# Two orders of work on TensorE in a stacked attention kernel: the causal slots, and the step of the local-attention stacks

## The chip, the cores and the metric

The kernel runs on one core of a Trainium2 chip. The metric is the device time of one execution in microseconds; three executions of the kernel before give a median of 4287.77 us (4284.89 to 4290.74). All data that the kernel computes with are f32, but for two mask operands in bf16.

## The reference, cut to what matters

The program is a chain of eight stages on a residual stream x of 4 x 512 tokens with 128 features; each stage adds its result to x and reads the layer-normed x: causal attention (`attn_a`), a stack of local-attention layers (`ffn0`), channel attention, the same stack again (`ffn1`), window attention, a mixture of experts, time attention, and the experts again. Two of them are touched.

- Causal attention: 16 heads of 64 features. q, k, v of one pair of heads by 128 x 128 products, logits with a causal mask, softmax, values, output product.
- The local-attention stack, twice with the same weights: 6 layers. In each, 16 heads of 64 features; q and k are normed to length one, rotated by position; each window of 32 queries looks at 64 keys (its own window and the one before); softmax; values; output product added to x. Then layer norm, a product to 2 x 341 features, `a * gelu(gate)`, and a product back, added to x.

## The kernel before, in words

**The stack** (`ffn_stack`). A superstep `s` is one layer of one of the 4 sequences, so 24 supersteps per stack; each has 4 steps `k` = 0 to 3, one per tile of 128 tokens. Each engine executes a list of its own, written out by hand step by step; semaphores join the lists, and an engine waits in place when its next instruction's semaphores are not there. The work is staggered: in step n, tile n is projected and rotated (front), tile n-1 gets its logits (attend), tile n-2 its probabilities turned and its values weighed (out), and tile n-3 its output product (add). TensorE's list in a step before (lines 709 to 798): `project` 0, 1 (L647); `turn` 0 (L657, transposes of q); the output product (L739); `turn` 1 (of k); `project` 2, 3; `scores` (a mask product L666 in tiles of 64 rows, then 128 products L676 in tiles of 64 rows x 32 columns); `turn_probs` (L684); `project_v` (L652); `weigh_values` (128 products L695 in tiles of 64 x 64). The second half of a layer (centre L756, mean of squares L765, `gate` L702, `up` L707, `down` L790, one sequence at a time over 512 tokens) is spread over the steps of the next supersteps: one or two groups per step.

The PSUM tiles tie the engines: `ps_f` holds the four projections in turn, so `project` 2, 3 wait for VectorE to have rotated the first two (`rotated`), and `project_v` for the second two; the next step's `project` 0 waits for ScalarE's copy of v (`v_ready`); `ps_t` holds the transposes and the weighed values, each copied out by ScalarE (qT L591, kT L598, probsT L618, oT L583). VectorE multiplies by the tables (L453, L458), sums squares (L465), takes the row maximum and the difference, sums. GpSimd (POOL) adds the two parts of the rotation (L413), norms q and k (L419) and the probabilities (L426).

SP issues all DMAs in order. Once a tile's v is copied out, `spread` rearranges it by 8 or 10 DMAs (1 MB in all) for `weigh_values` two steps on. Weights follow in the same queue: 1.5 MB of projection weights (`load_qkv`) behind the spread of k = 0, `load_o` (0.5 MB) behind that of k = 1, `load_mlp` (W1 and W2, 0.5 MB) behind that of k = 2.

**Causal attention** (`causal_attention`). One step per pair of heads (8) and sequence (4); each has 4 slots, t = 0 to 3, one per query tile, with t + 1 key tiles. TensorE's list in slot t (L1048 to L1066 are the projections and the output product): `scores` (for both heads L1003, tiles of 64 rows, then the causal mask L1006 in bf16 on the full array); `turn` of slot t-2 (L1015); `weigh_values` of slot t-3 (L1028, tiles of 64 columns); then one of the products for q, k, v or the output, on the full array. ScalarE does in each slot `copy_pT` (t-2), then `exp` (t), and in slot 2 the copy of the weighed values (L988), for which `weigh_values` of the next slot 3 waits (`o_ready`).

**Window attention** is not touched, but its TensorE list (L1624 to L1662) has the longest runs of small products, and the prediction reads it.

```python
                if t.out:
                    wait(pe, pT_ready, o + 1)
                    wait_spread(pe, s if k >= 2 else s - 1, (k + 2) % TPB)
                    weigh_values(p)
```

## Time and profile before

| | us |
|---|---|
| median of three executions | 4287.77 |
| profiled execution, device time | 4297.24 |
| its span, first to last instruction | 4295.5 |
| TensorE busy | 4040.7 (94%) |
| VectorE busy | 2977.1 (69%) |
| ScalarE busy | 2691.3 (63%) |
| GpSimd busy | 2202.9 (51%) |
| causal attention, from 28 to 460 us | 432 |
| first stack, from 467 to 2043 us | 1576 |
| second stack, from 2200 to 3730 us | 1530 |
| window attention, within 3770 to 3975 us | 205 |

In the timelines below a row is a group of like instructions in order of time; PE is the matmul, PEld the weight load. The duration of a PE row includes the modelled end of its last matmul, so the start of one row to the start of the next is the better measure of what a group costs. "[0.86 <-issue]" is idle time ahead of the row in which the engine waited for no semaphore that the profile shows.

### The profile page before, as it was taken

Reading aid. Unit: us, or ns where it says so; the run is one execution under the profiler, and the core shown is the slowest. Engines: PE = TensorE matmul, PEld = TensorE weight load, DVE = VectorE, ACT = ScalarE, POOL = GpSimd, SP = SyncE. Lnnn points to the kernel's source line nnn. Section 1 sums busy time; section 2 is a strip of 40 time slices with the busy share of each in tenths; the row PEclk is TensorE's granted clock in tenths of the full one; section 3 lists DMA queues with packets and bytes.
Section 4 is the critical chain, followed back from the end, with each engine's and each line's share of the span. In section 5 each row is a group of like instructions: output and inputs, shape, how many; then the busy total and the mean of one; then the engine's idle time right before and its main releaser. Section 6 shows DMA issues by size and latency. Waiting matters only on the chain. (4 is left out here: it accounts for less than half of the span.)

```text
span 4295.5 us, 162956 instructions
## 1 busy us (share of the span) xinstructions
PE 4040.7 (94%) x70368; PEld 2714.7 (63%) x70368; DVE 2977.1 (69%) x4823; ACT 2691.3 (63%) x4781; POOL 2202.9 (51%) x1306
## 2 busy tenths in 40 slices
PE   7999799999999999999679999999999999977959
PEld 4666466666666666666456666666666666656746
DVE  5666677777777777777467777777777777655444
ACT  5666567666666676676356666666666766634343
POOL 1000466666666666666066666666666666521313
PEclk9999899999999999999789999999999999988979
DMA  1000244434343443443034434443434434200000
GB/s 58 23 22 19 75 112 109 106 106 114 97 113 98 113 108 98 112 108 91 8 103 103 118 103 104 107 113 100 111 100 110 109 97 114 72 6 4 1 4 11
DMA packets 234223, 352.15 MB, mean 82 GB/s; under 512 B 35776, under 2 KB 116272, under 8 KB 227376
## 3 DMA queue, kind: packets, MB, share of 16 engines
q1 hardware_dynamic: 233520, 341.82, 30.0%
q8 instruction: 558, 9.14, 0.9%
q14 instruction: 145, 1.19, 0.1%
HBM read 139.30 MB, written 1.05 MB: 33 GB/s over the span
## 5 line engine op out<-in xcount | busy, mean ns | idle before, releaser
L413 POOL TENSOR_TENSOR ffn_qk<-ffn_cos_part,ffn_sin_part 128x1024 f32<-128x1024 f32 x384 | 904.2, 2355 | 345.9 <-DVE ffn_sin_part L458 345.9
L419 POOL TENSOR_TENSOR ffn_qk<-ffn_qk,ffn_norms 128x1024 f32<-128x1024 f32 x384 | 730.6, 1903 | 315.6 <-ACT ffn_norms L569 307.6
L453 DVE TENSOR_TENSOR ffn_cos_part<-ffn_ps_f,all_table 128x1024 f32<-128x1024 f32 x384 | 470.0, 1224 | 527.9 <-ACT ffn_squares L558 527.9
L647 PE MATMUL ffn_ps_f<-ffn_w_qk,ffn_R 128*128 128x512 f32 x1536 | 751.6, 612 | 11.3 <-DVE ffn_sin_part L458 6.9
L426 POOL TENSOR_TENSOR ffn_probs<-ffn_probs,ffn_inv_sum 128x1024 f32<-128x1024 f32 x192 | 365.3, 1903 | 459.6 <-DVE ffn_inv_sum L495 459.6
L558 ACT ACTIVATE ffn_squares<-ffn_ps_f 128x512 f32<-128x512 f32 x768 | 451.5, 598 | 83.8 <-PE ffn_ps_f L647 83.2
L458 DVE TENSOR_TENSOR ffn_sin_part<-ffn_ps_f,all_table 128x512 f32<-128x512 f32 x768 | 490.4, 680 | 0.0
L695 PEld LDWEIGHTS ffn_ps_t<-ffn_probsT,ffn_values 64*64 64x64 f32 x24576 | 376.2, 135 | 146.1 <-issue 106.6
L465 DVE TENSOR_REDUCE ffn_sum_sq<-ffn_squares 128x16 f32<-128x1024 f32 x384 | 463.6, 1207 | 0.0
L657 PEld LDWEIGHTS ffn_ps_t<-all_ident,ffn_qk 128*128 128x128 f32 x3072 | 350.8, 141 | 145.4 <-issue 142.3
L657 PE MATMUL ffn_ps_t<-all_ident,ffn_qk 128*128 128x128 f32 x3072 | 399.9, 273 | 29.3 <-ACT ffn_oT L583 24.5
L647 PEld LDWEIGHTS ffn_ps_f<-ffn_w_qk,ffn_R 128*128 128x128 f32 x1536 | 263.5, 191 | 213.8 <-issue 186.8
L695 PE MATMUL ffn_ps_t<-ffn_probsT,ffn_values 64*64 64x32 f32 x24576 | 397.8, 220 | 0.5 <-issue 0.4
L490 DVE TENSOR_REDUCE ffn_row_sum<-ffn_probs 128x16 f32<-128x1024 f32 x192 | 234.2, 1220 | 234.0 <-ACT ffn_probs L632 234.0
L652 PE MATMUL ffn_ps_f<-ffn_w_v,ffn_R 128*128 128x512 f32 x768 | 366.1, 599 | 11.8 <-DVE ffn_sin_part L458 11.7
L739 PE MATMUL ffn_ps_m<-ffn_oT,ffn_w_o 128*128 128x128 f32 x3072 | 374.8, 275 | 1.0 <-ACT ffn_oT L583 0.8
L739 PEld LDWEIGHTS ffn_ps_m<-ffn_oT,ffn_w_o 128*128 128x128 f32 x3072 | 358.1, 192 | 3.2 <-ACT ffn_oT L583 3.2
L618 ACT ACTIVATE ffn_probsT<-ffn_ps_t 128x1024 f32<-128x1024 f32 x192 | 195.7, 1019 | 262.6 <-PE ffn_ps_t L684 262.6
L598 ACT ACTIVATE ffn_kT<-ffn_ps_t 128x1024 f32<-128x1024 f32 x192 | 196.5, 1023 | 241.1 <-PE ffn_ps_t L657 240.6
L676 PE MATMUL ffn_ps_s<-ffn_kT,ffn_qT 64*32 64x64 f32 x24576 | 291.9, 225 | 10.2 <-issue 9.6
L676 PEld LDWEIGHTS ffn_ps_s<-ffn_kT,ffn_qT 64*32 64x32 f32 x24576 | 256.2, 105 | 58.3 <-issue 58.0
L628 ACT ACTIVATE ffn_v_rows<-ffn_ps_f 128x1024 f32<-128x1024 f32 x192 | 194.9, 1015 | 115.8 <-PE ffn_ps_f L652 115.5
(356 smaller groups left out, 6532.4 us busy)
## 6 DMA issues: line engine op xcount, KB each, us to landing
...
```

What stands on the lines that cost most here:

```text
L413: pool.tensor_tensor(qk[:, g, :], cos_part[:, :], sin_part[:, :], ALU.add).then_inc(summed, 1)
L419: pool.tensor_tensor(view, view, norms[:, g, :].unsqueeze(2).to_broadcast([P, HEADS, DH]), ALU.mult).then_inc(qk_ready, 1)
L453: dve.tensor_tensor(cos_part[:, :].rearrange("p (h e) -> p h e", e=DH), ps_f[:, :].rearrange("p (h e) -> p h e", e=DH), cos, ALU.mult)
L458: last = dve.tensor_tensor(out[:, :, half, :], src[:, :, 1 - half, :], sin, ALU.mult)
L465: dve.tensor_reduce(sum_sq[:, g, :], squares[:, :, :].rearrange("p b (h e) -> p (b h) e", e=DH), AX.X, ALU.add).then_inc(sumsq_ready, 1)
L558: act.activation(squares[:, c % 2, :], ps_f[:, 512 * (c % 2):512 * (c % 2) + 512], ACT.Square).then_inc(squared, 1)
L647: pe.matmul(ps_f[:, 512 * (c % 2):512 * (c % 2) + 512], R[:, s % B, P * k:P * k + P], w_qk[:, s % 2, 512 * c:512 * c + 512], start=True, s ...
L652: pe.matmul(ps_f[:, 512 * u:512 * u + 512], R[:, s % B, P * k:P * k + P], cols, start=True, stop=True).then_inc(v_full, 1)
L657: last = pe.transpose(ps_t[:, P * c:P * c + P], qk[:, g, P * c:P * c + P], ident[:, :])
L676: last = pe.matmul(bank[q, h, SEEN * c:SEEN * c + SEEN], qT[rows, c, q], keys, start=False, stop=(c == PAIRS - 1), tile_position=(DH * h, ...
L695: last = pe.matmul(ps_t[DH * h:DH * h + DH, at:at + WINDOW], values[rows, p, w, cols], probsT[rows, h, j, WINDOW * w:WINDOW * w + WINDOW], ...
L739: last = pe.matmul(ps_m[1][:, 0:P], w_o[:, c, :], oT[:, c, :], start=(c == 0), stop=(c == PAIRS - 1))
```

## The change

Nothing is computed differently; instructions are moved, and one kind is split.

**Causal slots.** The mask is now written first (`mask`, with `start=True`), at the end of the slot ahead, behind the products of the full array. `scores` then accumulates on it and is split in two column ranges: the 128 columns under the mask, then the others. `weigh_values` comes ahead of `turn`. A slot reads: scores, weigh_values, turn, full-array product, mask of the next slot.

**The step of the stack.** TensorE's list in a step is now: project 0, 1; turn 0; a first part of the second half of a layer (k = 0: up 0, 1; k = 1: down 0, 1; k = 2: down 2 and centre; k = 3: gate 0, 1); turn 1; project 2, 3; turn_probs; a second part (k = 0: up 2; k = 2: mean; k = 3: gate 2); scores; weigh_values; project_v; the output product, now of tile n-2 instead of n-3. The lists of the other engines follow: VectorE adds the output first in the next step, ScalarE copies oT in the same step behind the copy of probsT, and ahead of the second `rnorm` and the copy of v; the gelu of all three chunks is in k = 3, and the first `rnorm` of that step stands behind it. GpSimd adds the bias of the layer norm at the end of k = 2. SP loads W1 and W2 ahead of the spread of k = 2 instead of behind it, with W1 on an earlier condition.

The diff of SP's and TensorE's lists (the moves on the other engines are those told above):

```diff
@@ -237,9 +239,8 @@
                 self.i, self.a, self.o, self.w, self.p = n, n - 1, n - 2, n - 3, k % 2
                 self.front, self.attend, self.out, self.add = (0 <= n - lag < STEPS for lag in range(4))
-                self.m = s - 1 if k == 3 else s - 2
-                self.mlp = 0 <= self.m < SUPER
-                self.ws = s if k == 3 else s - 1
+                self.m, self.d = s - 1, s - 2
+                self.early, self.late = (0 <= q < SUPER for q in (s - 1, s - 2))
         TAIL = 2
@@ -283,8 +284,9 @@
                 sp.dma_start(w_o[:, :, :], dram["Wo"][l].rearrange("(c p) d -> p c d", p=P)).then_inc(wo_loaded, 16)
             def load_mlp(l, b):
+                wait(sp, u_full, 3 * (B * l + b))
+                sp.dma_start(w_1[:, :], dram["W1"][l]).then_inc(w12_loaded, 16)
                 wait(sp, down_full, B * l + b)
-                sp.dma_start(w_1[:, :], dram["W1"][l]).then_inc(w12_loaded, 16)
                 sp.dma_start(w_2[:, 0:2, :], dram["W2"][l, 0:256, :].rearrange("(c p) d -> p c d", p=P)).then_inc(w12_loaded, 16)
                 sp.dma_start(w_2[0:FF - 256, 2, :], dram["W2"][l, 256:FF, :]).then_inc(w12_loaded, 16)
@@ -323,11 +325,11 @@
                         load_qkv(l + 1, 0)
                     spread(s, 1)
                     load_o(l, b)
-                    spread(s, 2)
                     if b > 0:
                         load_mlp(l, b - 1)
                     elif not static or l > 0:
                         load_mlp(l - 1, B - 1)
+                    spread(s, 2)
                     spread(s, 3)
...
@@ -706,8 +706,16 @@
                 lo, n = FF_CHUNKS[c]
                 pe.matmul(ps_m[c % 2][0:n, :], w_1[:, lo:lo + n], xn[:, :], start=True, stop=True).then_inc(u_full, 1)
+            def down(d, c):
+                n = FF_CHUNKS[c][1]
+                wait(pe, hid_ready, 3 * d + 3)
+                last = pe.matmul(ps_m[0][:, :], w_2[0:n, c, :], hidden[0:n, c, :], start=(c == 0), stop=(c == 2))
+                if c == 2:
+                    last.then_inc(down_full, 1)
             def step(t):
-                s, k, i, a, o, w, p, m = t.s, t.k, t.i, t.a, t.o, t.w, t.p, t.m
+                s, k, i, a, o, w, p, m, d = t.s, t.k, t.i, t.a, t.o, t.w, t.p, t.m, t.d
                 if t.front:
                     if k == 0:
                         wait(pe, wqkv_loaded, 32 * (s + 1))
@@ -715,30 +723,32 @@
                     wait(pe, v_ready, i)
                     project(s, k, 0)
                     project(s, k, 1)
-                if t.mlp and k == 1:
-                    wait(pe, gelu_ready, 3 * m + 1)
-                    gate(m, 2)
                 if t.attend:
                     wait(pe, qk_ready, 2 * a + 1)
                     wait(pe, o_ready, w + 1 if t.add else 0)
                     turn(0, qT_full)
-                if t.add:
-                    wait(pe, o_ready, w + 1)
-                    wait(pe, x1_ready, w)
-                    if k == 3:
-                        wait(pe, wo_loaded, 16 * (s + 1))
-                    if k == 0 and t.mlp:
-                        wait(pe, mlog_ready, m + 1)
-                    if k == 1 and t.mlp:
-                        wait(pe, gelu_ready, 3 * m + 2)
-                    if k == 2 and t.mlp:
-                        wait(pe, hid_ready, 3 * m + 2)
-                    if k == 3:
-                        wait(pe, x_ready, B + s - 1)
-                    for c in range(PAIRS):
-                        last = pe.matmul(ps_m[1][:, 0:P], w_o[:, c, :], oT[:, c, :], start=(c == 0),
-                                         stop=(c == PAIRS - 1))
-                    last.then_inc(y_full, 1)
+                if t.late and k == 0:
+                    wait(pe, gelu_ready, 3 * d + 3)
+                    up(d, 0)
+                    wait(pe, x1_ready, w + 1 if t.add else STEPS)
+                    up(d, 1)
+                if t.late and k == 1:
+                    down(d, 0)
+                    down(d, 1)
+                if t.late and k == 2:
+                    down(d, 2)
+                if t.early and k == 2:
+                    wait(pe, x1_ready, w + 1)
+                    pe.matmul(ps_m[1][:, :], centre[:, :], R1[:, m % B, 0:S], start=True, stop=True).then_inc(cen_full, 1)
+                if t.early and k == 3:
+                    wait(pe, xn_ready, m + 1)
+                    wait(pe, w12_loaded, 48 * (m + 1))
+                    gate(m, 0)
+                    wait(pe, x1_ready, w + 1 if t.add else STEPS)
+                    gate(m, 1)
                 if t.attend:
                     wait(pe, qk_ready, 2 * a + 2)
                     wait(pe, qT_ready, a + 1)
@@ -747,52 +757,49 @@
                     wait(pe, rotated, 2 * i + 1)
                     project(s, k, 2)
                     project(s, k, 3)
-                if t.mlp and k == 2:
-                    wait(pe, hid_ready, 3 * m + 1)
-                    up(m, 2)
-                if t.mlp and k == 3:
-                    wait(pe, x1_ready, TPB * m + TPB)
-                    wait(pe, hid_ready, 3 * m)
-                    pe.matmul(ps_m[0][:, :], centre[:, :], R1[:, m % B, 0:S], start=True, stop=True).then_inc(cen_full, 1)
+                if t.out:
+                    wait(pe, p_ready, o + 1)
+                    wait(pe, kT_ready, a + 1 if t.attend else STEPS)
+                    turn_probs(o, p)
+                if t.late and k == 0:
+                    wait(pe, hid_ready, 3 * d + 1)
+                    up(d, 2)
+                if t.early and k == 2:
+                    wait(pe, msq_ready, m + 1)
+                    wait(pe, x_ready, B + m)
+                    pe.matmul(ps_m[0][:, :], mean[:, :], squares_m[:, :], start=True, stop=True).then_inc(var_full, 1)
+                if t.early and k == 3:
+                    wait(pe, gelu_ready, 3 * m + 1)
+                    gate(m, 2)
                 if t.attend:
                     wait(pe, kT_ready, a + 1)
                     wait(pe, diff_ready, a)
                     scores(a, (k + 3) % TPB)
-                if t.mlp and k == 3:
-                    wait(pe, msq_ready, m + 1)
-                    wait(pe, x1_ready, w + 1 if t.add else STEPS)
-                    wait(pe, x_ready, B + m)
-                    pe.matmul(ps_m[1][:, :], mean[:, :], squares_m[:, :], start=True, stop=True).then_inc(var_full, 1)
                 if t.out:
-                    wait(pe, p_ready, o + 1)
-                    wait(pe, kT_ready, a + 1 if t.attend else STEPS)
-                    turn_probs(o, p)
-                if t.mlp and k == 0:
-                    wait(pe, xn_ready, m + 1)
-                    wait(pe, w12_loaded, 48 * (m + 1))
-                    gate(m, 0)
-                    wait(pe, x1_ready, w + 1 if t.add else STEPS)
-                    gate(m, 1)
-                if t.mlp and k == 1:
-                    wait(pe, gelu_ready, 3 * m + 3)
-                    up(m, 0)
-                    wait(pe, x1_ready, w + 1 if t.add else STEPS)
-                    up(m, 1)
+                    wait(pe, pT_ready, o + 1)
+                    wait_spread(pe, s if k >= 2 else s - 1, (k + 2) % TPB)
+                    weigh_values(p)
                 if t.front:
                     wait(pe, rotated, 2 * i + 2)
                     project_v(s, k, 0)
                     project_v(s, k, 1)
-                if t.mlp and k == 2:
-                    wait(pe, x1_ready, w + 1 if t.add else STEPS)
-                    for c, (lo, n) in enumerate(FF_CHUNKS):
-                        wait(pe, hid_ready, 3 * m + max(c + 1, 2))
-                        last = pe.matmul(ps_m[1][:, :], w_2[0:n, c, :], hidden[0:n, c, :], start=(c == 0), stop=(c == 2))
-                    last.then_inc(down_full, 1)
                 if t.out:
-                    wait(pe, pT_ready, o + 1)
-                    wait_spread(pe, s if k >= 2 else s - 1, (k + 2) % TPB)
-                    weigh_values(p)
+                    wait(pe, o_ready, o + 1)
+                    wait(pe, x1_ready, o)
+                    if k == 2:
+                        wait(pe, wo_loaded, 16 * (s + 1))
+                    if t.late and k == 0:
+                        wait(pe, hid_ready, 3 * d + 2)
+                    if t.early and k == 2:
+                        wait(pe, xg_ready, m + 1)
+                    if t.early and k == 3:
+                        wait(pe, gelu_ready, 3 * m + 2)
+                    for c in range(PAIRS):
+                        last = pe.matmul(ps_m[1][:, 0:P], w_o[:, c, :], oT[:, c, :], start=(c == 0),
+                                         stop=(c == PAIRS - 1))
+                    last.then_inc(y_full, 1)
                 for e in exits(s, k):
                     wait(pe, x_ready, B + e + 1)
                     wait(pe, v_ready, STEPS)
@@ -992,19 +999,25 @@
         @block.tensor
         def _(pe):
+            def mask(a, t):
+                wait(pe, exp_ready, 2 * (TPB * a + t - 1))
+                for h in range(2):
+                    pe.matmul(ps_s[t % 2][h][:, P * t:P * t + P], identb[:, :], causal[:, :], start=True, stop=False)
             def scores(a, p, t):
-                u = TPB * a + t
                 if t == 0:
                     wait(pe, q_ready, a + 1)
                     wait(pe, k_ready, a + 1)
-                wait(pe, exp_ready, 2 * (u - 1))
-                for h in range(2):
-                    rows = slice(DH * h, DH * h + DH)
-                    pe.matmul(ps_s[t % 2][h][:, 0:cols(t)], qT[rows, p, P * t:P * t + P], kT[rows, p, 0:cols(t)],
-                              start=True, stop=False, tile_position=(DH * h, 0))
-                for h in range(2):
-                    pe.matmul(ps_s[t % 2][h][:, P * t:P * t + P], identb[:, :], causal[:, :], start=False,
-                              stop=True).then_inc(s_full, 1)
+                for lo, hi in [(P * t, cols(t)), (0, P * t)]:
+                    for h in range(2):
+                        if lo < hi:
+                            rows = slice(DH * h, DH * h + DH)
+                            last = pe.matmul(ps_s[t % 2][h][:, lo:hi], qT[rows, p, P * t:P * t + P], kT[rows, p, lo:hi],
+                                             start=False, stop=(lo == 0), tile_position=(DH * h, 0))
+                            if lo == 0:
+                                last.then_inc(s_full, 1)
             def turn(a, t):
                 u = TPB * a + t
@@ -1036,11 +1049,11 @@
                 for t in range(TPB):
                     if s.has(t):
                         scores(a, 1 - p, t)
+                    if s.has(t - 3):
+                        weigh_values(a, 1 - p if t == 3 else p, t - 3)
                     if s.has(t - 2):
                         turn(a, t - 2)
-                    if s.has(t - 3):
-                        weigh_values(a, 1 - p if t == 3 else p, t - 3)
                     if s.front and t == 0:
                         wait(pe, (w_loaded0, w_loaded1)[p], 16 * (i // 2 + 1))
                         wait(pe, v_ready, i)
@@ -1066,6 +1079,8 @@
                             last = pe.matmul(ps_x[:, P * t_:P * t_ + P], oT[:, P * t_:P * t_ + P], w_out[:, p, :],
                                              start=True, stop=True)
                         last.then_inc(z_full, 1)
+                    if s.has(t + 1):
+                        mask(a if t < TPB - 1 else a + 1, (t + 1) % TPB)
             normed.tensor(pe)
             pe.wait_ge(made, 2)
```

## Rows read from the trace of the kernel before

**Rows 1.** Page, parts 1 and 3: busy time, and the queue that brings instructions.
```profile
PE 4040.7 (94%) x70368; PEld 2714.7 (63%) x70368; DVE 2977.1 (69%) x4823; ACT 2691.3 (63%) x4781; POOL 2202.9 (51%) x1306
...
q8 instruction: 558, 9.14, 0.9%
```

**Rows 2.** Stretch and us, busy: PE, PEld, DVE, ACT, POOL; clock, DMA, GB/s.
```profile
28.00:460.00 432.00, 424.03 (x3328) 265.62 (x3328) 273.61 (x757) 267.92 (x837) 9.68 (x26) 1.00 0.08 21
467.00:2043.00 1576.00, 1538.64 (x30066) 1024.41 (x30065) 1182.44 (x1472) 1067.71 (x1716) 1017.21 (x503) 0.99 0.40 105
```

**Rows 3.** Timeline of PE, causal attention: start us, us, line, shapes, count.
```profile
204.33 1.12 PE L1048 MATMUL attn_a_ps_x<-attn_a_YT,attn_a_w_pair 128*128 128x512 f32 x2
205.39 0.70 PE L1003 MATMUL attn_a_ps_s<-attn_a_kT,attn_a_qT 64*128 64x256 f32 x4
206.02 0.29 PE L1006 MATMUL attn_a_ps_s<-attn_a_causal,all_identb 128*128 128x128 bf16 x2
206.14 1.04 PE L1015 MATMUL attn_a_ps_pT<-all_ident,attn_a_probs 128*128 128x128 f32 x8
207.12 0.88 PE L1028 MATMUL attn_a_ps_o<-attn_a_probsT,attn_a_v 128*64 128x128 f32 x12
207.92 1.13 PE L1052 MATMUL attn_a_ps_x<-attn_a_YT,attn_a_w_pair 128*128 128x512 f32 x2
```

**Rows 4.** Timeline of PE, first stack: around the gate of a step k = 1.
```profile
998.37 1.09 PE L702 MATMUL ffn_ps_m<-ffn_xn,ffn_w 128*85 128x512 f32 x2
999.95 1.06 PE L657 MATMUL ffn_ps_t<-all_ident,ffn_qk 128*128 128x128 f32 x8 [0.49 <-ACT ffn_oT L583]
...
1013.51 1.98 PE L647 MATMUL ffn_ps_f<-ffn_w_qk,ffn_R 128*128 128x512 f32 x4
```

**Rows 5.** Timeline of PE, first stack: one step k = 0.
```profile
1046.03 1.98 PE L647 MATMUL ffn_ps_f<-ffn_w_qk,ffn_R 128*128 128x512 f32 x4
...
1051.39 1.88 PE L647 MATMUL ffn_ps_f<-ffn_w_qk,ffn_R 128*128 128x512 f32 x4
1053.20 0.39 PE L666 MATMUL ffn_ps_s<-ffn_mask,ffn_places 64*128 64x512 bf16 x2
1053.52 1.16 PE L676 MATMUL ffn_ps_s<-ffn_kT,ffn_qT 64*32 64x64 f32 x95
1055.38 0.48 PE L676 MATMUL ffn_ps_s<-ffn_kT,ffn_qT 64*32 64x64 f32 x33 [0.70 <-issue]
...
1060.25 2.07 PE L695 MATMUL ffn_ps_t<-ffn_probsT,ffn_values 64*64 64x32 f32 x128
1062.25 1.98 PE L647 MATMUL ffn_ps_f<-ffn_w_qk,ffn_R 128*128 128x512 f32 x4
```

**Rows 6.** Timeline of PE, window attention.
```profile
3927.11 0.99 PE L1646 MATMUL window_ps_s<-window_kT,window_q_quad 32*32 32x96 f32 x64
...
3931.61 0.95 PE L1646 MATMUL window_ps_s<-window_kT,window_q_quad 32*32 32x96 f32 x60 [0.58 <-issue]
...
3935.69 0.99 PE L1646 MATMUL window_ps_s<-window_kT,window_q_quad 32*32 32x96 f32 x64
3936.62 1.07 PE L1662 MATMUL window_ps_o<-window_values,window_probsT 104*32 104x18 f32 x105
3939.35 0.40 PE L1662 MATMUL window_ps_o<-window_values,window_probsT 104*32 104x18 f32 x23 [1.66 <-issue]
```

**Rows 7.** DMA, 3936.8 to 3936.9 us and 1073.5 to 1074 us: the instruction queue.
```profile
q8 instruction: 1, 0.02, 75.2%
...
q8 instruction: 1, 0.02, 17.9%
```

**Rows 8.** DMA, 1062.5 to 1073.5 us: the only queue that moved anything.
```profile
q1 hardware_dynamic: 919, 2.61, 83.9%
```

**Rows 9.** Page, part 5: VectorE's two products of the rotation.
```profile
L453 DVE TENSOR_TENSOR ffn_cos_part<-ffn_ps_f,all_table 128x1024 f32<-128x1024 f32 x384 | 470.0, 1224 | 527.9 <-ACT ffn_squares L558 527.9
...
L458 DVE TENSOR_TENSOR ffn_sin_part<-ffn_ps_f,all_table 128x512 f32<-128x512 f32 x768 | 490.4, 680 | 0.0
```

110 lines of the change are left out of this document (54 added, 56 removed).

## The prediction

> **What bounds the kernel now.** I read busy time by engine first: TensorE is busy 94% of the span, no other engine over 69% [rows 1]. Then busy time by stretch: 424 of 432 us in causal attention and 1539 of 1576 us in the first stack, both at a granted clock of 0.99 to 1.00 [rows 2]; the second stack (2200 to 3730 us) reads the same. So in both places that the change touches TensorE's own list sets the end, and what counts is how long that list takes when it runs on without waiting. For that I read its timeline group by group, from start to start.
>
> In the list there are four kinds of lost time.
>
> 1. *A switch of the array's tiling.* Two matmuls of 512 columns need 0.86 us (four in 1.81, less the end of the group: 0.43 each) [rows 5]; the same two between a group in column tiles and one in row tiles take 1.06 (204.33 to 205.39) [rows 3]. So 0.20 us goes with the way into and out of a tiling. L1028, 12 matmuls in column tiles, pairs 0.109 us apart, takes 0.80 instead of 0.65: 0.15. L1003 (4 of 256 columns, two tiles at a time) takes 0.63 instead of 0.43: 0.20 [rows 3].
> 2. *A data wait in step k = 1 of the stack*: L702 from 998.37 to 999.95 is 1.58 us for two matmuls of 0.43, so 0.72 is a wait (the profile names the copy of oT); the projection ahead of it, 2.14 instead of 1.82 us, hides another 0.32 [rows 4].
> 3. *Bringing instructions.* The instruction queue moved 9.14 MB in 558 packets, 16.4 KB each, for 70368 matmuls, as many weight loads and some semaphore instructions [rows 1]: 256 instructions in a packet. In window attention TensorE stops at 3931.61 and at 3939.35 in the middle of a run of small products, "issue" being the only reason given, 0.6 to 0.9 us and 1.7 us long [rows 6]; 254 matmuls with their loads lie between, two packets' worth. The packet that ends the second stop starts at 3936.8 [rows 7], 2.5 us ahead of the resumption and 1.0 us behind the instruction 320 places ahead of the stopped one (105 matmuls of L1662 and 55 of L1646, 3935.8). From instruction 320-ahead to resumption: 3939.35 - 3935.8 = 3.55 us; at the first stop, by the same count (3927.84), 3.77 us. [...] A run of 320 instructions faster than that must stop, if a packet's edge lies in it.
> 4. *The same, with a DMA burst.* While SP's burst of rearrangement and 1.5 MB of weights runs (1062.5 to 1073.5), the instruction queue moves nothing [rows 8]; its next packet starts only at the burst's end [rows 7]. So in the step k = 1 a request waits until some 11.4 us after the step's first projection at 1062.25 [rows 5]. The stop of 0.9 us within L676 at 1055.38 [rows 5] is such a case behind a burst without weights.
>
> [...]
>
> **The change part by part.**
>
> *Causal slots, 128 of them.* Switches per slot fall from four (full to rows, rows to full for the mask, full to columns, columns to full) to three (full to rows, rows to columns, columns to full), each 0.15 to 0.20 [rows 3], so 0.12 to 0.17 less, the mask's own streaming unchanged (0.12 from 206.02 to 206.14). Against it, three of four slots have four more matmuls with loads, as the columns are split; no row shows it: nothing if the loads hide under the streaming, as those of L1028 do, at most one uncovered load pair of 0.10 a slot; I take 0.02. Waits: `turn` now comes behind `weigh_values`, so ScalarE's copy and exp of the slot move back by up to 1.0 us; followed through the four slots only one wait closes, `weigh_values` of slot 3 on the copy of oT, about 0.1 us late once in four slots (3 us in all). 128 x 0.14 - 3 = 15 us gained; bounds 0 and 22.
>
> [...]
>
> *The stacks, 48 supersteps.* The four clean steps before are 17.28 (996.23 to 1013.51) [rows 4], 17.11, 15.41 and 16.22 - 0.86 = 15.36 us [rows 5]: 65.2; the mean with stops is 1576 / 24 = 65.7 [rows 2]. In the new order:
>
> - One switch fewer in each step: `turn_probs` is no longer behind `scores`; 4 x 0.16 = 0.6.
> - The wait of k = 1 goes, as no gate stands ahead of the transposes: 1.04. Is another late? `project` 2, 3 wait for the first rotation: two squares behind the projections (about 2.4 us into the step), 1.22 and 2 x 0.68 [rows 9], so 5.0; TensorE comes there after 1.72 + 0.87 + 1.72 + 0.87 = 5.2. Covered, by 0.2. The copy of v: behind `project_v` now stands the output product (1.79), against 1.02 of copy and 0.5 of what ScalarE still does: covered. `weigh_values` on the copy of probsT: `scores` stands between. So a superstep without stops is 65.2 - 1.6 = 63.5.
> - In the first six steps of each stack no layer's second half fills the place between the transposes, and `project` 2, 3 wait 1 to 1.5 us: about 10 us lost in both stacks.
> - SP: W1 and W2 go ahead of the spread of k = 2, whose v is copied only after that step, so the waits on `u_full` and `down_full` hold nothing up; the load has ten microseconds more than it needs. Zero.
> - **`weigh_values` now follows `scores` directly.** Before, 260 instructions (0.32 + 1.41 us) had slow groups on both sides, 256 (2.0 us) likewise [rows 5]: no 320 in a row under 3.8 us. Now 516 stand in a row in 3.75 us. 320 from the mask's start take 1.74 + 60 x 0.0078 = 2.2 us, 320 that end with `weigh_values` 2.35. Each edge of a packet whose request falls into the 196 places from the mask on, or up to some 17 beside them, stops TensorE for 3.7 - 2.25 = 1.45 us. 213 of 256 positions: 1.2 us in a step. The edges wander, as a superstep is not a whole number of packets, so I take the mean. Nothing hides it: TensorE is the bound. For three steps 3.6.
> - In k = 1 the burst with the projection weights delays the packet: it starts 10.9 us into the step (v is copied 0.5 us sooner against the step than before), usable at 13.3; TensorE wants it between 10.3 and 11.9. 2.2 us on the mean.
>
> Stops in a superstep: 5.8 us. New superstep: 63.5 + 5.8 = 69.3, against 65.7: 3.6 slower, x 48 = 173.
>
> Sum against the profiled execution: 4297.2 - 15 + 10 + 173 = 4465; that execution lies 9.5 above the median of the runs, so 4456, rounded to **4450**, 3.8% slower.
>
> Bounds of the stop: the latency at its lowest, 3.3 us (packets are never closer in this trace), in all four steps: 0.83 x 1.05 x 4 = 3.5, so 67.0 and 4345. At its highest, 4.1 us (a burst's tail on top) and 3 us in k = 1: 3 x 1.6 + 3 = 7.8, so 71.3 and about 4550.
>
> **The rivals.**
>
> *The stops stay out.* [...] Then only the gains are left: 4288 - 15 + 10 - 48 x 2.2 = **4177**, faster by 2.6%. This is the case of the other side; it decides at a latency under 2.3 us for 320 instructions. Against it: [rows 6] is a clean 3.55, with no DMA about [rows 7]. Chance 0.14, a place between both (stops in half of the steps, 4290 to 4340) 0.05.
>
> *Data waits on top.* The cover of 0.2 us for `project` 2, 3 fails, for instance as ScalarE's exp of the step ahead holds back the squares by 1 us: 192 x 0.8 = 150 more, 4600; or each burst's tail delays the packets of all steps. For it: the thin cover; against: a stop in the step ahead gives the other engines time to catch up. Chance 0.09.
>
> *The causal slots lose* what the split costs (0.1 x 128 = 13): moves the sum by 15, not its sign.
>
> **How the numbers follow.** Forecast 0.72, data waits 0.09, between 0.05, no stops 0.14. The range from 4310 to 4560 leaves out the rival with no stops and part of the dearest; the forecast's own is 4345 to 4550. This kernel's measurement tells 0.2% (9 us) from no change. Faster 0.16, within 0.02, slower 0.82.
>
> **What would show it.** In a timeline of a step: `scores` and `weigh_values` back to back, with one idle piece of 1 to 1.6 us by "issue" in most steps, inside `weigh_values`, 2 to 3 in the step that follows the projection weights; steps of 17 us and more. No gap between L702 and the transposes. Causal attention 417 us instead of 432. Wrong it is if `weigh_values` stands in one piece of 2.0 us in most steps; then steps are 15.9 us.

## The result, and the profile after

The changed kernel takes **4915.1 us** (median of 4 runs, 4905.4 to 4924.2), the kernel before 4286.3 beside it: ratio 1.146, with a 95% interval from 1.144 to 1.148. It is slower, as forecast, but by 14.6% and not by 3.8%; 4915 lies far outside the range from 4310 to 4560.

Page of the changed kernel: busy time, the instruction queue, and three groups (busy us, mean ns of one, then the idle time before them and what ended it).

```profile
PE 4283.8 (87%) x70752; PEld 2936.8 (60%) x70752; DVE 2970.1 (61%) x4823; ACT 2686.6 (55%) x4781; POOL 2203.2 (45%) x1306
...
q8 instruction: 560, 9.18, 0.8%
...
L695 PE MATMUL ffn_ps_t<-ffn_probsT,ffn_values 64*64 64x32 f32 x24576 | 504.1, 234 | 282.0 <-issue 279.5
...
L652 PE MATMUL ffn_ps_f<-ffn_w_v,ffn_R 128*128 128x512 f32 x768 | 542.9, 846 | 12.7 <-DVE ffn_sin_part L460 9.1
...
L676 PE MATMUL ffn_ps_s<-ffn_kT,ffn_qT 64*32 64x64 f32 x24576 | 301.7, 227 | 90.8 <-issue 89.6
```

Against [rows 1], VectorE, ScalarE and GpSimd are busy as long as before. TensorE is busy 243 us longer and idle 365 us longer, though it got only 384 more matmuls (the split columns of the causal slots). Where it idles, two lines stand out, `weigh_values` (L695) and `scores` (L676), with "issue" as the reason: 369 us.

Stretches of the changed kernel (busy us of PE, PEld, DVE, ACT, POOL; then the granted clock, DMA share, GB/s):

```profile
28.00:450.00 422.00, 409.25 (x3716) 295.79 (x3716) 276.85 (x772) 263.88 (x842) 12.33 (x34) 0.99 0.08 24
600.00:2200.00 1600.00, 1428.66 (x25900) 963.04 (x25899) 1019.88 (x1279) 921.28 (x1478) 873.41 (x432) 0.93 0.34 90
2700.00:4200.00 1500.00, 1341.39 (x23777) 901.11 (x23776) 932.74 (x1168) 845.49 (x1357) 801.18 (x397) 0.91 0.33 88
```

In the stacks the granted clock is 0.91 to 0.93, where [rows 2] had 0.99: part of the time it stands at the lower of the two levels that the trace's records show (0.5 instead of 1.0). The waits of TensorE in the first stack, 600 to 2200 us (us in total, times, longest):

```profile
PE ffn_ps_t L695 <- issue: 126.4, 76, 3.0
PE ffn_ps_s L676 <- issue: 33.4, 17, 3.2
PE ffn_ps_t L684 <- ACT ffn_kT L596: 7.8, 20, 0.4
```

And the timeline of TensorE over parts of three steps:

```profile
1015.57 0.41 PE L695 MATMUL ffn_ps_t<-ffn_probsT,ffn_values 64*64 64x32 f32 x11
1018.52 3.42 PE L695 MATMUL ffn_ps_t<-ffn_probsT,ffn_values 64*64 64x32 f32 x117 [2.54 <-issue]
1021.87 3.53 PE L652 MATMUL ffn_ps_f<-ffn_w_v,ffn_R 128*128 128x512 f32 x4
1025.24 1.95 PE L800 MATMUL ffn_ps_m<-ffn_oT,ffn_w_o 128*128 128x128 f32 x16
...
1037.49 1.35 PE L695 MATMUL ffn_ps_t<-ffn_probsT,ffn_values 64*64 64x32 f32 x76
1040.12 1.00 PE L695 MATMUL ffn_ps_t<-ffn_probsT,ffn_values 64*64 64x32 f32 x52 [1.27 <-issue]
1041.05 1.98 PE L652 MATMUL ffn_ps_f<-ffn_w_v,ffn_R 128*128 128x512 f32 x4
...
1053.01 1.02 PE L702 MATMUL ffn_ps_m<-ffn_xn,ffn_w 128*85 128x512 f32 x2
1053.96 0.39 PE L666 MATMUL ffn_ps_s<-ffn_mask,ffn_places 64*128 64x512 bf16 x2
1054.28 1.48 PE L676 MATMUL ffn_ps_s<-ffn_kT,ffn_qT 64*32 64x64 f32 x128
1055.69 2.07 PE L695 MATMUL ffn_ps_t<-ffn_probsT,ffn_values 64*64 64x32 f32 x128
```

Read it in three steps. At 1055.69 `weigh_values` stands in one piece of 2.07 us: no stop. At 1037.49 it is cut, as forecast: an idle piece of 1.27 us by "issue". At 1015.57 the stop is 2.54 us long, and what comes **behind** it is new: the other 117 matmuls take 3.42 us instead of 1.9, and four products of 512 columns (L652) take 3.53 instead of 1.98. The trace's clock records stand at the lower level from 1018.20 to 1025.02 us. The forecast had no such term.

For the account I take a superstep, four steps, as the mean from output product to output product over 650 to 2000 and over 2750 to 3650 us (first / second stack). "Stops" are the gaps inside a group, from the start of one matmul to the start of the next; "half clock" is the time in which the trace's records show the lower level. Both are us in a superstep, worked out from each kernel's trace. Of the stops of over 0.3 us in these two lines, all 225 of the changed kernel and all 24 of the kernel before lie at one place when TensorE's instructions (matmuls, weight loads and semaphore instructions) are counted in 256s. A packet holds as many: in the trace of before TensorE's list has 142895 instructions (2 x 70368 matmuls and loads, 2139 semaphore instructions, 20 others) and the queue moved 558 packets [rows 1], 256.1 to each. In these stops TensorE resumed 2.15 to 3.1 us after a packet's transfer started (median 2.4). So I read that place as a packet's edge.

| kernel | time | superstep | stops in `weigh_values` | in `scores` | half clock |
|---|---|---|---|---|---|
| before | 4286 | 65.6 / 65.7 | 0.0 / 0.0 | 0.3 / 0.4 | 0 / 0 |
| after | 4915 | 78.3 / 79.7 | 6.9 / 6.6 | 2.0 / 2.2 | 11.2 / 14.6 |
| e2, filler | 4816 | 76.5 / 76.3 | 0.7 / 0.6 | 2.6 / 2.8 | 2.3 / 1.5 |
| e3, v between | 4766 | 75.5 / 75.4 | 0.3 / 0.6 | 2.5 / 2.2 | 3.9 / 4.1 |
| e4, early output | 4361 | 66.7 / 66.7 | 0.1 / 0.1 | 0.7 / 1.0 | 0.2 / 0 |
| e5, small weights | 4744 | 74.5 / 75.0 | 6.2 / 6.1 | 1.0 / 1.2 | 5.7 / 6.7 |
| e6, all small | 4764 | 75.6 / 75.3 | 6.4 / 6.2 | 1.0 / 1.0 | 8.1 / 8.0 |
| e7, product between | 4779 | 76.2 / 75.2 | 4.6 / 4.2 | 3.0 / 2.3 | 7.8 / 8.1 |
| e8, stacks only | 4937 | 78.4 / 79.4 | 7.1 / 7.2 | 2.4 / 2.6 | 10.3 / 12.1 |
| e9, adjacent only | 4907 | 77.6 / 77.0 | 5.9 / 5.3 | 0.1 / 0.2 | 5.5 / 5.3 |
| e10, apart | 4352 | 66.3 / 66.3 | 0.2 / 0.0 | 0.7 / 0.8 | 0 / 0 |
| e11, filler, small weights | 4668 | 73.3 / 73.2 | 0.1 / 0.2 | 1.0 / 1.0 | 0 / 0 |

At the lower level TensorE is about half as fast: the four products of L652 above take 3.37 us from start to start, 3.15 of them at that level (to 1025.02), and 1.82 a step later at the higher one; 3.15 / 2 + 0.22 = 1.80. So I count half of that time as lost; of the 570 us at the lower level between 500 and 4000 us only 32 lie inside stops, so hardly any is counted twice. For the changed kernel: 63.5 (the superstep without stops, as forecast) + 8.9 of stops + 11.2 / 2 + 0.4 (the wait for kT, in the waits above) = 78.4, against 78.3; in the second stack 63.5 + 8.8 + 7.3 + 0.4 = 80.0 against 79.7. The account closes here to 0.3 us; for the kernels below it is up to some 1.2 us short. The 63.5 is the forecast's figure and was not measured by itself. Over the whole kernel: both stacks with what lies between them last 3930.1 us instead of 3311.4, 619 more; causal attention ends 13.0 us sooner (441.5 instead of 454.5).

### The profile page after: what moved, and what is told of

Its sections match the earlier page's. It is cut to its first block and busy times, and to the rows that moved or that the text cites. A ratio compares the mean times of both kernels' runs of the same rounds, so it can differ in the third digit from the quotient of the medians.

```text
span 4903.6 us, 163654 instructions
## 1 busy us (share of the span) xinstructions
PE 4283.8 (87%) x70752; PEld 2936.8 (60%) x70752; DVE 2970.1 (61%) x4823; ACT 2686.6 (55%) x4781; POOL 2203.2 (45%) x1306
## 5 line engine op out<-in xcount | busy, mean ns | idle before, releaser
L695 PE MATMUL ffn_ps_t<-ffn_probsT,ffn_values 64*64 64x32 f32 x24576 | 504.1, 234 | 282.0 <-issue 279.5
L647 PE MATMUL ffn_ps_f<-ffn_w_qk,ffn_R 128*128 128x512 f32 x1536 | 732.0, 599 | 11.3 <-DVE ffn_sin_part L460 6.9
L622 ACT ACTIVATE ffn_oT<-ffn_ps_t 128x1024 f32<-128x1024 f32 x192 | 196.6, 1024 | 893.6 <-PE ffn_ps_t L695 893.6
L695 PEld LDWEIGHTS ffn_ps_t<-ffn_probsT,ffn_values 64*64 64x64 f32 x24576 | 461.9, 151 | 319.0 <-issue 299.9
L652 PE MATMUL ffn_ps_f<-ffn_w_v,ffn_R 128*128 128x512 f32 x768 | 542.9, 846 | 12.7 <-DVE ffn_sin_part L460 9.1
L800 PEld LDWEIGHTS ffn_ps_m<-ffn_oT,ffn_w_o 128*128 128x128 f32 x3072 | 416.0, 209 | 142.7 <-issue 118.8
L800 PE MATMUL ffn_ps_m<-ffn_oT,ffn_w_o 128*128 128x128 f32 x3072 | 404.6, 288 | 4.8 <-ACT ffn_oT L622 4.5
L676 PE MATMUL ffn_ps_s<-ffn_kT,ffn_qT 64*32 64x64 f32 x24576 | 301.7, 227 | 90.8 <-issue 89.6
L676 PEld LDWEIGHTS ffn_ps_s<-ffn_kT,ffn_qT 64*32 64x32 f32 x24576 | 259.7, 106 | 144.2 <-issue 143.5
```

What stands on the lines that cost most here:

```text
L647: pe.matmul(ps_f[:, 512 * (c % 2):512 * (c % 2) + 512], R[:, s % B, P * k:P * k + P], w_qk[:, s % 2, 512 * c:512 * c + 512], start=True, s ...
L652: pe.matmul(ps_f[:, 512 * u:512 * u + 512], R[:, s % B, P * k:P * k + P], cols, start=True, stop=True).then_inc(v_full, 1)
L676: last = pe.matmul(bank[q, h, SEEN * c:SEEN * c + SEEN], qT[rows, c, q], keys, start=False, stop=(c == PAIRS - 1), tile_position=(DH * h, ...
L695: last = pe.matmul(ps_t[DH * h:DH * h + DH, at:at + WINDOW], values[rows, p, w, cols], probsT[rows, h, j, WINDOW * w:WINDOW * w + WINDOW], ...
L800: last = pe.matmul(ps_m[1][:, 0:P], w_o[:, c, :], oT[:, c, :], start=(c == 0), stop=(c == PAIRS - 1))
```

## The experiments

**Each part by itself.** First only the causal slots' new order, with the stacks as before.

```diff
- (causal_attention of the kernel before)
+ (causal_attention of the changed kernel)
```

> The causal slots in the new order, the stacks as in the kernel before. If the causal part is worth what its switches cost, 0.14 us a slot less one small wait in four: 15 us faster, 4272 (0.35%). In the trace of the changed kernel that stage already reads 422 us of 450 where 432 stood, so 10 to 16 us. If the slower time came from this part, it would show here: over 4300.

Measured: 4279.8, ratio 0.9974 (0.9963 to 0.9984), 10 us off the median (7 to 16 by the interval). The stage ends at 441.7 instead of 454.5 us. The expected 15 us lies at the edge of that. Then only the stacks, with the causal attention of before:

> The stacks of the changed kernel with the causal attention of the kernel before. If the two parts add up, as causal attention alone gave 10 us, this is the changed kernel's time + 10 = 4925 (4915 to 4935), and the whole of the loss of 14.6% is the stacks'. If the new causal slots shift the packets against the stacks and so have a part in the stops, it could be anywhere from 4850 to 4950.

Measured: 4937.1, ratio 1.150 (1.147 to 1.153). Against the changed kernel's 1.146 this is 0.004, or 18 us, more; the causal part alone gave 10, and the intervals of both ratios are 7 to 14 us wide on either side. They add up within what can be told, and the whole loss is the stacks'.

**Something between the two fast groups.** Two dead products of 512 columns between `scores` and `weigh_values`:

```diff
+ for h in range(2):
+     pe.matmul(ps_t[:, 512 * h:512 * h + 512], ident[:, :], probsT[:, h, :, :]..., start=True, stop=True)
  weigh_values(p)
```

Theory 1, here and in the next two runs, takes the stops for packets' edges inside the two fast groups, and the half clock for what follows the longer stops. With the filler between them it had 63.5 + 7.7 + about 1 = 72 us in a superstep, about 4600, with stops left behind the projection weights alone.

> The changed kernel with work added: between the scores and the weighing of the values, two f32 products of 512 columns go into the PSUM tile that the weighing then overwrites; nothing else moves. They cost 1.72 us and a part of a switch in each of 192 steps, some 350 us. [...] Theory 2 (the stops are waits of the weighing, for the copy of the probabilities or for the rearranged values, that the profile calls issue): they stay, hidden in part by the filler, which fills 1.9 us of each: no faster than 4915. Theory 3 (the array's change from tiles of 64 x 32 to 64 x 64 is dear): it is now split in two changes, 4915 + 350 less the price of the one, over 5000.

Measured: 4816.3, ratio 1.122 (1.120 to 1.124). The filler in TensorE's timeline, and TensorE's waits from 600 to 2000 us:

```profile
1016.02 1.99 PE L784 MATMUL ffn_ps_t<-ffn_probsT,all_ident 128*128 128x512 f32 x4
```

```profile
PE ffn_ps_s L676 <- issue: 43.8, 20, 3.4
PE ffn_ps_t L695 <- issue: 8.9, 16, 1.2
```

The stops in `weigh_values` fall from 126 us in 1600 to 9 in 1400, as theory 1 says. Theory 2 (no faster than 4915) and theory 3 (over 5000) are refuted. The expected 4600 is missed by 216 us all the same: the filler's 7.7 us in a superstep (4 matmuls and one more switch in each step) stood in it, but with about 1 us for all the rest, while stops of up to 3.4 us stay, now in `scores`. Measured parts: 63.5 + 7.7 + 3.3 of stops + 1.2 for the clock + 0.4 for kT = 76.1 against 76.5 measured.

**The same with useful work**: the projection of v between the two groups.

```diff
- weigh_values(p)
  project_v(s, k, 0)
  project_v(s, k, 1)
+ weigh_values(p)
```

> The changed kernel with the projection of v between the scores and the weighing, instead of behind the weighing. One switch more (0.15 to 0.2 us a step) and the output product now stands directly behind the weighing, so it waits 1.1 to 1.3 us for the copy of the weighed values. Theory 1: no stops and full clock but for the steps with projection weights: 63.5 + 4 x 1.4 = 69 us in a superstep, about 4460. Theories 2 and 3: the stops stay in the weighing, 4915 and more.

Measured: 4766.2, ratio 1.111 (1.109 to 1.113). The waits of TensorE, 600 to 2000 us:

```profile
PE ffn_ps_m L800 <- ACT ffn_oT L622: 84.2, 74, 1.2
PE ffn_ps_s L676 <- issue: 43.8, 22, 3.4
...
PE ffn_ps_t L695 <- issue: 3.7, 6, 1.4
```

`weigh_values` is nearly free of stops, and the output product, which now follows it directly, waits 1.1 us for the copy of oT in every step, 4.6 us in a superstep, as expected. Still the figure is **a miss**, 306 us over the expected 4460: 2.8 us of stops stay in a superstep, nearly all in `scores`, 3.9 to 4.1 us are at half clock, and about 1 us is not accounted for.

**And the output product out of the way of that wait**, behind the first two projections of the next step (in the kernel before it stands one group later). ScalarE's copy of oT moves with it, to the start of that step:

```diff
  project(s, k, 1)
+ (wait for oT, output product)
  ...
  weigh_values(p)
- (wait for oT, output product)
```

> A new schedule: the causal slots and the places of the layer's second half as in the changed kernel, but the projection of v between the scores and the weighing, and the output product behind the first two projections of the next step, where ScalarE's copy of the weighed values lies under these. Same number of switches as in the kernel before, no long run of small products, no wait in step k = 1. Theory 1: 16.0 us a step, 64.2 in a superstep against 65.6, so 67 us less, and 12 for the causal slots: 4205 to 4230, faster than both. If the slower time lies in the places of the layer's second half or in the moved loads, it stays: over 4400.

Measured: 4361.4, ratio 1.017 (1.015 to 1.018): slower than the kernel before, and **a miss** of 131 us against the expected 4205 to 4230. Against the kernel with v between, 405 us are back with one wait fewer and the fast groups still apart; only 1 us of stops a superstep is left, and hardly any half clock. But 66.7 is not under 65.6: its steps take 16.0 us at best, and waits for the rotation (0.5 us in a superstep) and for kT (0.4) come on top.

**The bursts of transfers.** The weights' loads cut to 8 columns:

```diff
- sp.dma_start(w_qk[:, q, :], ...)   (and w_v, w_o, w_1, w_2)
+ sp.dma_start(w_qk[:, q, 0:8], ...)
```

> The changed kernel, but from the second superstep on each load of projection, output and MLP weights moves 8 columns of 128 to 2x... instead of the whole matrix (so later products use old weights; the count of transfers, waits and semaphores stays). The rearrangement of v stays whole. Theory A (a packet of 256 instructions is asked for too late behind a fast run, a burst of transfers on the queues delays it further, and the clock falls behind long stops): the stops of 2 to 3 us in the steps that follow the weights (31 behind the projection weights with 75 us, 22 behind the others with 39 us, in the 22 supersteps from 600 to 2300) shrink to the mean of the rest, 1.4 us, so 1.8 us less in a superstep, and about 1 to 2 us less at half clock: 4915 - 48 x 3 = about 4770. Rival B (stop length doesn't hang on the transfers, it is the fast run alone): 4915, within 20. Rival C (the stops are not instruction fetches, but follow from the changed order of the other engines): 4915 too.

Measured: 4743.8, ratio 1.105 (1.100 to 1.110), by theory A (4770) and not by B or C (4915). Stops of over 2.4 us are gone (3.3 was the longest), and a superstep has 1.7 us less of stops and 5.5 us less at half clock, in the first stack. Then the rearrangement of v too:

```diff
- sp.dma_start(values[...], v_rows[row:row + n, q, u, :])
+ sp.dma_start(values[..., 0:8], v_rows[row:row + n, q, u, 0:8])
```

> As the run with small weights, and the rearrangement of v moves 8 columns of each row too, so that hardly a byte moves in the stacks beside the instructions. Theory A: the latency from request to use falls to 3.6 us for every packet, as in the window attention of the kernel before; a stop is then 1.2 to 1.35 us in at most 0.83 of the steps, 4.2 us in a superstep, none longer than 1.8; if the clock falls only behind stops of over some 2 us, little time at half clock is left: superstep 63.5 + 4.2 + 0 to 2 = 68 to 70, total 4400 to 4500. Rival B (stops the same whatever moves): 4900. Rival D (the bursts are all of it, and a packet comes in under 2.3 us when nothing else moves): supersteps of 63.5 to 64, total 4200 to 4230.

Measured: 4763.8, ratio 1.110 (1.106 to 1.113): **a miss**, 260 us over theory A, and nothing of rival D. Hardly a byte moves, 4 GB/s, and the stops are as in the run with small weights alone. From the trace, the timeline of a stop:

```profile
1006.08 1.71 PE L693 MATMUL ffn_ps_s<-ffn_kT,ffn_qT 64*32 64x64 f32 x128
1007.72 1.35 PE L712 MATMUL ffn_ps_t<-ffn_probsT,ffn_values 64*64 64x32 f32 x76
1010.91 1.71 PE L712 MATMUL ffn_ps_t<-ffn_probsT,ffn_values 64*64 64x32 f32 x52 [1.83 <-issue]
1012.54 3.78 PE L669 MATMUL ffn_ps_f<-ffn_w_v,ffn_R 128*128 128x512 f32 x4
```

The resumed matmul is the 77th of its group; 320 instructions back is the 45th of `scores`, at 1006.65: 4.3 us, and no burst about. Its packet is the only thing that moves from 1008.5 to 1008.9, in the sixth of the 40 slices below, so at 1008.55, 2.35 us ahead of the resumption:

```profile
DMA  0000090000000000000000000000000000000000
...
q8 instruction: 1, 0.02, 16.3%
```

So the loads of weights lengthen some stops, but 7.3 of the 8.9 us are there without them. The expectation had set the rest too low, at 4.2 us, with 3.6 us where the stops in `weigh_values` show 4.3 (median, from the instruction 320 back to the resumption), and the clock too: behind the stop above, L669 takes 3.78 us instead of 1.98. (This run shrinks the bytes, not the number of transfers; what the many small ones do to the packets is not separated.)

**A dose.** One product of 0.86 us between the groups, in three steps of four:

```diff
- (third chunk of up, mean of squares or third chunk of gate)
  scores(a, (k + 3) % TPB)
+ (the same)
  weigh_values(p)
```

> The changed kernel, with the one product that steps 0, 2 and 3 issue ahead of the scores (third chunk of up, mean of squares, third chunk of gate: 2 instruction pairs, 0.86 us) moved between the scores and the weighing of the values. Nothing else differs. Theory A: each stop in these three steps is shorter by at most 0.86 us where the product lies between the request and the stop, so 3 x 0.83 x 0.86 = 2.1 us less in a superstep, and 1 to 2 us less at half clock: 4915 - 48 x 4 = about 4720 (4680 to 4800). Step 1 keeps its stops as they are. Rival C (the order against the other engines makes the stops): 4915 or slower, as scores are the same and the product comes later.

Measured: 4779.1, ratio 1.113 (1.110 to 1.116), within the expected 4680 to 4800. The stops in `weigh_values` fall by 2.3 us a superstep (2.1 expected) and the time at half clock by 3.4; 1.0 us comes back as longer stops in `scores`.

**The cause alone, in the kernel before.** If the adjacency is all, then moving one group must reproduce the loss, with all else as before.

```diff
- scores(a, (k + 3) % TPB)       (ahead of turn_probs)
  ...
  project_v(s, k, 1)
  ...
+ scores(a, (k + 3) % TPB)
  weigh_values(p)
```

> The kernel before with one group moved in TensorE's list: scores no longer stands ahead of turn_probs but directly ahead of weigh_values, behind the projection of v; the MLP products, the output product, the loads and the lists of all other engines stay as they were before. Theory A (the two fast groups side by side make the loss, in the changed kernel too): stops of 7 to 9 us in a superstep at instruction 193 of 256, mostly inside weigh_values, some 8 to 11 us at half clock, superstep 65.0 - 0.6 + 8 + 4 to 5 = 76 to 77.5, total 4290 + 48 x 11.5 = about 4840 (4780 to 4900). Rival C (the new places of the MLP products and of the output product, or the new lists of ScalarE and VectorE, have a part of over 3 us a superstep in the loss): under 4700, or with new waits on data named in front of other groups.

> As the run with scores directly ahead of weigh_values, but with scores one group earlier, so that the projection of v (4 products of 512 columns, 1.8 us) stands between the two. Everything else is the same. Theory A: hardly a stop in weigh_values, 1 us in a superstep within scores, superstep 65 to 66.5, total 4290 to 4360; the two kernels differ by over 400 us for one group's place. Rival (scores late in the step is what costs, as its logits, exponentials and sums come late): both are slow alike, by the waits of turn_probs for the probabilities.

Measured: 4907.0, ratio 1.143 (1.140 to 1.146), with the groups side by side, and 4351.7, ratio 1.014 (1.011 to 1.016), with the projection of v between them. The same matmuls, the same lists on every other engine: 555 us for one place, 144 of them by a wait on data that came with it (below). Waits of TensorE in the adjacent kernel, 600 to 2000 us:

```profile
PE ffn_ps_t L695 <- issue: 94.0, 61, 2.2
PE ffn_ps_f L652 <- DVE ffn_sin_part L458: 53.6, 72, 1.4
```

and in the one with the groups apart:

```profile
PE ffn_ps_s L676 <- issue: 11.1, 16, 1.5
PE ffn_ps_t L657 <- ACT ffn_oT L583: 10.3, 21, 0.5
PE ffn_ps_t L695 <- issue: 1.9, 4, 0.8
```

The first took 67 us more than the expected 4840 and lies 7 above its range, as a new wait on data came too: the projection of v, now ahead of `scores`, waits for the rotation, 3.0 us in a superstep. So it is 65.2 - 0.6 + 6.0 of stops + 2.8 for the clock + 3.0 = 76.4 against 77.6; 1.2 us is not accounted for. Against the kernel with the groups apart, stops and clock are 5.1 + 2.8 = 7.9 us a superstep, some 380 of the 555 us. Its trace is the cleanest to read a stop in:

```profile
1020.00 1.48 PE L676 MATMUL ffn_ps_s<-ffn_kT,ffn_qT 64*32 64x64 f32 x128
1021.41 1.24 PE L695 MATMUL ffn_ps_t<-ffn_probsT,ffn_values 64*64 64x32 f32 x71
1024.08 1.02 PE L695 MATMUL ffn_ps_t<-ffn_probsT,ffn_values 64*64 64x32 f32 x57 [1.43 <-issue]
1025.03 3.56 PE L647 MATMUL ffn_ps_f<-ffn_w_qk,ffn_R 128*128 128x512 f32 x4
...
1041.61 2.07 PE L695 MATMUL ffn_ps_t<-ffn_probsT,ffn_values 64*64 64x32 f32 x128
1043.61 1.98 PE L647 MATMUL ffn_ps_f<-ffn_w_qk,ffn_R 128*128 128x512 f32 x4
```

Of 145 packet edges in `weigh_values`, 25 lie in its first 40 instructions: one stop. The 120 others all stop TensorE, 1.77 us each (the median from the instruction 320 back to the resumption is 3.9 to 4.0, and TensorE works off what lies between in 2.1). And the clock: of 24 steps without a stop none has half clock behind it, of 18 with a stop of 1.0 to 1.5 us one has, of 102 with a longer one 53 have.

**The stops left in scores.** Filler and small weights together:

> The changed kernel with both the two filler products between scores and weigh_values (two products of the f32 array, 4 instructions of 0.43 us, 1.72 us and one switch of tiling of 0.2 in a step) and the weight loads cut to 8 columns from the second superstep on. With the filler alone a superstep was 76.8: 63.5 + 4 x 1.92 for the filler + 0.4 for a wait on kT + 3.4 of stops + 1.3 of half clock = 76.3. What was left of the stops lay in scores, up to 3.6 us each, behind the bursts of weights (25 behind the projection weights, 39 us of 75). Theory A: these go, stops under 1 us in a superstep, hardly any half clock: superstep 72 to 73, total 4816 - 48 x 4 = 4620. Rival: the stops in scores come from the fast group alone and stay: 4816.

Measured: 4667.9, ratio 1.087 (1.084 to 1.090). The waits, 600 to 2000 us:

```profile
PE ffn_ps_s L689 <- issue: 15.1, 19, 1.4
...
PE ffn_ps_t L708 <- issue: 0.9, 2, 0.6
```

The long stops in `scores` were the weights' (43.8 us to 15.1), and no half clock is left at all, though short stops are. It is 48 us slower than the expected 4620, as 1.0 us of stops in a superstep stays in `scores`. The packets of these start 5.9 to 12.9 us (median 10.5) behind the instruction 320 back, so that count does not cover them. A nearer mark in the trace is the last semaphore instruction in TensorE's list ahead of the stop. In all 60 stops of over 0.3 us in `scores` here it stands 166 to 260 instructions back; the packet starts 0.7 to 1.7 us behind it (median 1.1), and the work resumes 3.2 to 4.3 us behind it (median 3.7), where from the instruction 320 back it is 8.5 to 15.3. In the kernel before, 22 such stops: 3.7 to 4.6 us (median 4.1). In `weigh_values` of the adjacent kernel it is 3.9 to 4.0 us from the instruction 320 back (median). For three stops in the window attention of before (resumed at 3829.55, 3908.46 and 3939.35 us) the last semaphore instruction is only 2.75 to 2.9 us ahead, and the instruction 320 back some 3.55 us. So neither mark fits all stops, and what makes a packet start was not shown: no run moved a semaphore instruction by itself.

**Two candidates.** The causal slots' order with one change to ScalarE's list in the stacks:

```diff
  if t.mlp and k == 0:
      gelu(m, 0)
-     gelu(m, 1)
  ...
      (k = 1: copy of oT)
+ if t.mlp and k == 1:
+     gelu(m, 1)
```

> A candidate that may beat both: the new causal slots, the stacks as before but for ScalarE's order in one place. Before, in the step k = 1 of each superstep the transposes wait 0.49 us for the copy of oT, as ScalarE does at the end of k = 0 the table load (1.28) and two gelus (0.57 each) first. Here the second gelu comes behind the copy of oT. Theory: the wait of 0.5 goes, and the projections 2 and 3, which wait for the rotation, move by as much as ScalarE's squares allow, which stay where they are: 0.37 us in a superstep, 48 x 0.37 = 18 us less than causal attention alone, 4262 (4258 to 4272), ratio 0.993 to 0.996. Rival: the squares come at the same time as before, the rotation ends at the same time, and the wait only moves from the transposes to projections 2 and 3: 4278 to 4282, the same as causal attention alone.

Measured: 4276.0, ratio 0.9957 (0.9941 to 0.9972), against 0.9974 for the causal slots alone, whose interval overlaps. TensorE's timeline in a step k = 1:

```profile
1050.23 1.09 PE L703 MATMUL ffn_ps_m<-ffn_xn,ffn_w 128*85 128x512 f32 x2
1051.23 1.06 PE L658 MATMUL ffn_ps_t<-all_ident,ffn_qk 128*128 128x128 f32 x8
...
1055.15 1.98 PE L648 MATMUL ffn_ps_f<-ffn_w_qk,ffn_R 128*128 128x512 f32 x4 [0.19 <-DVE ffn_sin_part L458]
```

The wait of [rows 4] is gone (1.00 us from the gate to the transposes instead of 1.58), but the projection behind them now waits for the rotation: the superstep gains 0.1 us, not 0.37. The rival was nearer. By its median it is the fastest kernel of this study, 0.4% ahead of the kernel before, but not told apart from the causal slots alone. Then the lesson applied to window attention:

```diff
+ wait(pe, diff_ready, 2 * a); scores(a, 1)
  project_v(a)
  (output product)
- wait(pe, diff_ready, 2 * a); scores(a, 1)
  weigh_values(o)
```

> The kernel with the second gelu behind the copy of oT (and the new causal slots), and in window attention the second half of the scores moved ahead of the projection of v and the output product, so that these (10 products, 1.5 us) stand between it and weigh_values. Before, the stage (16 steps) has 16 stops at instruction 193 of 256 from 3800 to 3945 us, 0.5 to 1.85 us each, 17 us in all, and some of it at half clock. Theory A carries over from the stacks to this stage: the run of 392 fast instructions (64 + 128 matmuls and their loads) is cut into 136 and 256; what is left is at most 0.7 us at the edges inside the last part of weigh_values and 0.8 in the first half of the scores: 8 to 10 us less of stops and 3 to 6 less of half clock, total 4276 - 12 = 4264 (4258 to 4270), ratio 0.992 to 0.994. Rival (the stage hangs on the data chain of ScalarE and VectorE, and the stops fill time that TensorE would wait anyway): 4272 to 4280, waits on data in place of issue in this stage.

Measured: 4289.6, ratio 0.999 (0.998 to 1.000): **a miss**, and behind the kernel that it starts from.

```profile
3883.65 1.11 PE L1625 MATMUL window_ps_p<-window_w_qkv,window_padded 128*96 128x128 f32 x8
3884.60 0.39 PE L1719 MATMUL window_ps_o<-window_w_out,window_oT 128*128 128x128 f32 x2
3885.46 1.11 PE L1671 MATMUL window_ps_o<-window_values,window_probsT 104*32 104x18 f32 x110 [0.47 <-ACT window_values L1599]
3888.83 0.36 PE L1671 MATMUL window_ps_o<-window_values,window_probsT 104*32 104x18 f32 x18 [2.26 <-issue]
```

The stop is longer than that of [rows 6] (1.66). The 220 instructions ahead of it in this group alone go in 1.1 us; the work put ahead of the group did not take the stop away, and a wait on data (0.47 us) came with it. In the four long stops of this group (1.9 to 2.8 us) the last semaphore instruction is 3.45 to 3.8 us ahead of the resumption, within the 3.2 to 4.3 us of the stops in `scores`, and the instruction 320 back 6.1 to 6.7. So a slow piece between two fast groups took the stops out of `weigh_values` in the stacks (6.9 to 0.3 us in a superstep with v between), and not here.

## Why the prediction was wrong in size

*Right.* The cause (a packet's edge inside a run of fast instructions), the place (`weigh_values`, in most steps), the sign, the superstep without stops (63.5, as far as the sum above closes with it), no gap between L702 and the transposes, and the causal part (15 forecast, 13.0 in the stage's end, 10 in the ratio).

*The missing term: the clock.* "A superstep without stops is 63.5" was added to stops of 5.8 as if all around them ran as before. The clock costs 5.6 us in a superstep of the first stack and 7.3 in the second, 48 x 6.45 = 310 us, two thirds of the miss of 465. No rival had it either. [rows 2] show 0.99 to 1.00 in stretches without long stops (the longest of `weigh_values` and `scores` is 0.94 us); window attention, from which I took the stops, was read for its stops alone. The trace of before had the hint (columns as in the stretches of the changed kernel):

```profile
3800.00:3945.00 145.00, 127.02 (x4282) 105.33 (x4276) 77.30 (x158) 67.31 (x92) 31.71 (x52) 0.92 0.02 4
```

The clock is 0.92 there, and the stretches at the lower level begin at 3830.35, 3908.86 and 3939.58 us, each within 0.8 us of the end of one of the three longest stops of these 145 us (1.76 to 1.85 us, from start to start), that of [rows 6] among them. The adjacent-only kernel shows the tie: no stop, no half clock (24 steps). That a stop lowers the clock, and not something that comes with it, is argued from the order in which they stand (in the changed kernel, between 500 and 4000 us, 97 of 106 stretches at the lower level begin within 6 us of the start of a stop); no run here set the clock by itself.

*The mis-sized term: the stops*, "Stops in a superstep: 5.8 us", 8.9 and 8.8 measured: 48 x 3.05 = 146 us of the miss. Its parts:

- "213 of 256 positions" holds: in the adjacent-only kernel 121 of 145 edges, 0.83. "1.45 us" each is 1.77 there and 1.8 to 1.85 in the changed kernel, as it is 3.9 to 4.0 us there from the instruction 320 back to the resumption and not 3.7, and 320 instructions go in 2.1 and not 2.25. In `weigh_values` this makes 6.9 and 6.6 us instead of 5.8, k = 1 included: about 1 us. That a packet is asked for 320 instructions ahead, from which "3.7 - 2.25" and the 213 positions were counted, was my estimate, and no run shows it. What the traces show is the stop: at packets' edges inside a run whose last 320 instructions TensorE worked off in under 3.3 us, it stopped in 12 of 12 cases before the change (0.5 us at least), in 138 of 138 in the changed kernel (0.26 at least) and in 168 of 168 in the adjacent-only kernel (0.6 at least).
- "196 places from the mask on" left `scores` out. There the changed kernel has about one stop of 2 us in a superstep, 2.0 and 2.2 us: two thirds of what the term lacked. The filler with small weights ties the long ones to the loads of weights, and in the short ones the work resumes 3.2 to 4.3 us behind the last semaphore instruction, a term that counting 320 instructions back lacks. "The load has ten microseconds more than it needs. Zero." was true of the data, but not of the packets of instructions: for the stops in `scores` they start up to 4.2 us behind that semaphore instruction with the filler alone (median 1.8, 64 stops), and up to 1.7 with small weights too (median 1.1, 60 stops). [rows 8], where no packet moves during the load, was the row that said so; in the changed kernel, of the 38 packets that start in one of the 36 bursts of over 8 us between 600 and 2000 us, or up to 1 us behind it, 31 start in its last microsecond or behind it. I had let the burst count in k = 1 alone.

*Not counted and small:* the wait for kT ahead of `turn_probs` (0.4 us in a superstep, 19 in all). The first six steps of each stack were not measured by themselves.

*The rivals.* "The stops stay out" is refuted by every trace with the two groups side by side. The stops are 0.3 to 0.4 us in a superstep of the kernel before, and with 516 fast instructions in a row 8.9 us, and the clock on top. "Data waits on top" (4600) did not come either: the one wait on data of any size that TensorE's waits show in the first stack is that for kT, 0.4 us in a superstep.

*The bounds.* "At its highest, 4.1 us" was taken for the stops alone, so the top of the range, 4560, stood for one unknown out of two. A range from a single mechanism is only as wide as that mechanism.
